# Expert weights of a two-layer attention and mixture-of-experts kernel: split once per layer and kept resident, with results added in memory

**Profile.** One profiled execution on the slowest core, in us unless ns is written; L12 is line 12 of the kernel. 1 busy time (PEld: TensorE's weight loads), 2 busy tenths in 40 slices (PEclk: granted clock), 3 DMA queues, 4 the chain that ended last, 5 costly groups with the idle time before them and its releaser, 6 DMA issues. The chain is left out here.

```text
span 2267.4 us, 50475 instructions
## 1 busy us (share of the span) xinstructions
PE 1901.6 (84%) x14492; PEld 1561.2 (69%) x14492; DVE 1757.4 (78%) x2925; ACT 1410.3 (62%) x2697; POOL 1437.6 (63%) x1712
## 2 busy tenths in 40 slices
PE   6999991069999999999994899999559989999991
PEld 5788881057777777777773677777448878777881
DVE  4788874369999999999983566666455579999994
ACT  3676661068788788788872566666322268888880
POOL 4777773757677667767764566666223348888881
PEclk9999996589999999999996999999779999999996
DMA  6511110220000000000004722211011121111116
GB/s 215 194 49 53 56 53 33 105 39 26 23 25 25 23 25 23 25 25 23 25 19 124 255 64 70 70 64 53 22 61 53 55 39 51 46 51 46 51 44 234
DMA packets 133200, 143.94 MB, mean 63 GB/s; under 512 B 30032, under 2 KB 117968, under 8 KB 133136
## 3 DMA queue, kind: packets, MB, share of 16 engines
q1 hardware_dynamic: 116144, 103.94, 15.3%
q0 software_dynamic: 12768, 35.01, 4.2%
q10 hardware_dynamic: 4224, 4.19, 0.5%
HBM read 77.30 MB, written 57.42 MB: 59 GB/s over the span
## 5 line engine op out<-in xcount | busy, mean ns | idle before, releaser
L54 DVE TENSOR_TENSOR f0r_wu_low<-W,f0r_wu_high 128x1024 fp32r<-128x1024 f32 x134 | 326.7, 2438 | 28.3 <-ACT f0r_wu_high L1410 28.3
L1556 POOL TENSOR_TENSOR f0r_wd_low<-W,f0r_wd_high 128x1024 fp32r<-128x1024 f32 x134 | 322.6, 2407 | 0.0
L1410 ACT CAST f0r_wg_high<-W 128x1024 fp32r x134 | 141.7, 1058 | 127.1 <-PEq L85 104.6
L1555 POOL TENSOR_TENSOR f0r_tock<-eps 128x1 f32<-128x1 f32 x134 | 62.3, 465 | 219.6 <-ACT f0r_wd_high L1410 217.5
L703 ACT COPY a_weightsT<-bank 128x512 f32<-128x512 f32 x256 | 147.6, 590 | 73.4 <-PE bank L870 70.4
L54 DVE TENSOR_TENSOR f0r_wg_low<-W,f0r_wg_high 128x1024 fp32r<-128x1024 f32 x134 | 162.2, 1211 | 13.6 <-ACT f0r_wg_high L1410 13.4
L1556 POOL TENSOR_TENSOR f1r_wd_low<-W,f1r_wd_high 128x1024 fp32r<-128x1024 f32 x71 | 170.0, 2394 | 0.0
L698 ACT ACTIVATE a_scores<-a_scores 128x512 f32<-128x512 f32 x256 | 161.5, 642 | 11.0 <-POOL a_scores L362 10.1
L54 DVE TENSOR_TENSOR f1r_wu_low<-W,f1r_wu_high 128x1024 fp32r<-128x1024 f32 x71 | 160.3, 2258 | 2.8 <-ACT f1r_wu_high L1410 1.1
L362 POOL TENSOR_TENSOR a_scores<-a_scores,a_mx 128x512 f32<-128x512 f32 x128 | 131.9, 1041 | 44.8 <-DVE a_mx L499 44.7
L870 PE MATMUL bank<-ident,a_scores 128*128 128x128 f32 x1024 | 155.5, 280 | 3.3 <-issue 3.0
(11 more groups left out here) (297 smaller groups left out, 6013.0 us busy)
## 6 DMA issues: line engine op xcount, KB each, us to landing
slots_in<-zeros SPq DMA_DIRECT2D x64, 258.0 KB, 3.0
W<-L_ffn_w SPq DMA_DIRECT2D x3, 4096.0 KB, 22.4
f1r_xin<-slots_in SPq DMA_DIRECT2D x71, 128.0 KB, 2.1
f0r_xin<-slots_in SPq DMA_DIRECT2D x67, 128.0 KB, 2.1
a_ctxT<-ctx SPq DMA_DIRECT2D x64, 128.0 KB, 2.2
X<-a_xw SPq DMA_DIRECT2D x64, 128.0 KB, 2.0
a_zin<-results SPq DMA_DIRECT2D x32, 256.0 KB, 2.8
W<-results SPq DMA_DIRECT2D x16, 512.0 KB, 10.3
```

What stands on the lines that cost most here:

```text
L54: return dve.tensor_tensor(out, whole, high.bitcast(F32), ALU.subtract)
L1410: act.copy(out, piece(which, u, e)).then_inc(w_high[which], 1)
L1555: pool.tensor_tensor(tock[:, slot:slot + 1], core.eps[:], core.eps[:], ALU.add)
L1556: pool.tensor_tensor(wd[1][:, slot], piece(2, u, e), wd[0][:, slot].bitcast(F32), ALU.subtract).then_inc(w_split[2], 1)
```

**Old kernel.**

- device time, median of 3: 2267.14 us (2266.89 to 2267.28)
- the profiled execution: its own time, its span: 2269.11 us, 2267.4 us
- TensorE busy, weight loads busy: 1901.6 us (84%), 1561.2 us (69%)
- VectorE, ScalarE, GpSimd busy: 1757.4 us (78%), 1410.3 us (62%), 1437.6 us (63%)
- mean granted clock of TensorE: 0.938
- low part of a gate piece on VectorE: 1.21 us
- low part of an up piece on VectorE: 2.44 us in the first layer, 2.26 us in the second
- low part of a down piece on GpSimd: 2.41 us
- high part of a piece on ScalarE: 1.06 us
- last store of a routed tile begins, last instruction ends: 2222.69 us, 2267.4 us

**Task.**

```python
x = x + attention0(layernorm(x), ctx)
x = x + ffn0(layernorm(x))          # 4 experts, hidden width 1024
x = x + attention1(layernorm(x), ctx)
x = x + ffn1(layernorm(x))          # 8 experts + 1 shared, hidden width 512
# one expert e on its tokens:
h = silu(x @ Wg[e]) * (x @ Wu[e])
out += gate[token, e] * (h @ Wd[e])
```

**Patch.** At the start of each layer's router and dispatch stages the whole set of expert weights is split into a high and a low part, in pieces of 128x1024, on ScalarE and VectorE; in the second layer part of this is done between the tiles of the shared expert and after its last one. The low part lies over the raw weights, and the high part of the down weights over `X`. The routed stage splits no weights: TensorE loads the expert's number into a register and reads its moving operand at an address from that register. The order of the three products is changed in gate and up, to high x high, high x low, low x high. Attention of the first layer and the shared expert write the residual rows to memory, and each routed tile is added to them there by an indirect DMA with an addition, one tile after the other. `finish`, and the addition of the two results in the second attention, are gone.

```diff
+    def experts(self, moe, part, which):
+        if which == 2 and part == 0:
+            flat = self.high_down[:].rearrange("p t d -> p (t d)")
+        elif which == 2:
+            flat = self.low_down[:]
+        else:
+            flat = (self.low if part else self.high)[:, which, :]
+        if which == 2:
+            return flat.rearrange("p (e c d) -> p e c d", e=moe.E, d=D)
+        return flat.rearrange("p (e c f) -> p e c f", e=moe.E, c=KC)
+    def pieces(self, down):
+        flat = lambda a: a.rearrange("p w s -> p (w s)")
+        if down:
+            trio = (flat(self.high_down[:]), self.low_down[:], self.raw_down[:])
+        else:
+            trio = (flat(self.high[:]), flat(self.low[:]), flat(self.raw[:]))
+        return lambda k: [a[:, bass.ds(k * PIECE, PIECE)] for a in trio]
...
+    def twins(self, one, other, shape, stack):
+        offset = -(-self.nc.sbuf_base // 32) * 32
+        tensor = self.sb(one[0], shape, stack, one[1])
+        return tensor, self.nc.alloc_sbuf_tensor_at(other[0], shape, other[1], offset=offset)
+    def rows_of(self, layer):
+        return self.sums[layer][0:self.nt * P, :].rearrange("(t p) d -> t p d", p=P)
...
+            def load_xz(t, p):
+                wait(sp, xnt_done, t - 1)
+                wait(sp, xb_ready, t - 1)
+                sp.dma_start(xz[:, p, :], before[t]).then_inc(xz_loaded[p], 16)
...
+                    sp.dma_start(core.rows_of(layer)[t], xw[:, p, :]).then_inc(x_kept[p], 16)
...
-            def add_results(t, p):
-                pool.wait_ge(z_loaded, 16 * (t + 1))
-                pool.tensor_tensor(zin[:, 0, :], zin[:, 0, :], zin[:, 1, :], ALU.add).then_inc(z_first, 1)
-                X_in_place()
-                wait(pool, xnt_done, t - 1)
-                pool.wait_ge(z_first, t + 1)
-                pool.tensor_tensor(xz[:, p, :], X[:, t, :], zin[:, 0, :], ALU.add).then_inc(z_added, 1)
...
+            if second:
+                for which in range(3):
+                    pool.wait_ge(shared_high, which + 1)
+                    rest(pool, core.shared(1, which), core.shared(None, which), core.shared(0, which))
...
+            if second:
+                act.wait_ge(shared_loaded, 48)
+                for which in range(3):
+                    act.copy(core.shared(0, which), core.shared(None, which)).then_inc(shared_high, 1)
+            act.wait_ge(core.experts_loaded, 48 * (moe.layer + 1))
+            for k in range(10 if second else 16):
+                high, low, raw = core.pieces(False)(k)
+                act.copy(high, raw).then_inc(core.high_ready[moe.layer], 1)
...
-        wg, wu = split("wg", [P, 2, KC, BANK]), split("wu", [P, KC, BANK])
-        wd = split("wd", [P, 2, 4, D])
...
+            def weight(which, u, e):
+                def moving(part, c):
+                    if not routed:
+                        return core.shared(part, which).rearrange("p (c f) -> p c f", f=D if which == 2 else BANK)[:, c, :]
+                    w = core.experts(moe, part, which)[:, bass.ds(e, 1)].squeeze(1)
+                    return w[:, 4 * u + c, :] if which == 2 else w[:, c, u * BANK:(u + 1) * BANK]
+                return moving
...
-            def gate(i, p, u):
+            def gate(i, p, u, e):
                 k, r = i * U + u, ring(p, u)
                 wait(pe, silu_done, k - 1)
-                product(Gb[r][:], of_x(p), [part[:, r if routed else 0] for part in wg], KC, True, True, (
-                    (0, 0, [(xt_high, i + 1)] + weights_there(w_high, 0, k)),
-                    (1, 0, [(xt_split, i + 1)]),
-                    (0, 1, weights_there(w_split, 0, k)))).then_inc(g_done, 1)
...
+                product(Yb[:, 0:D], lambda part, c: hT[part][:, c * P:(c + 1) * P], weight(2, u, e), 4,
                         u == 0, u == U - 1, (
-                            (0, 0, [(ht_high, k + 1)] + weights_there(w_high, 2, k)),
-                            (0, 1, weights_there(w_split, 2, k)),
-                            (1, 0, [(ht_split, k + 1)]))).then_inc(d_done, 1)
+                            (0, 0, ht_high, k + 1), (0, 1, None, 0), (1, 0, ht_split, k + 1))).then_inc(d_done, 1)
...
+                if routed and not p:
+                    later[1] = expert(i - 1) if within(i, 1, n + 1) else None
+                    later[0] = expert(i) if within(i, 0, n) else None
+                elif routed:
+                    later[1], later[0] = later[0], expert(i) if within(i, 0, n) else None
+                e, e_prev = later
...
+            def result(i, p):
                 dve.wait_ge(d_done, (i + 1) * U)
                 if not routed:
-                    dve.tensor_tensor(X[:, i, :], Yb[:, 0:D], X[:, i, :], ALU.add).then_inc(y_ready, 1)
+                    wait(dve, kept[p], 8 * (i - p))
+                    dve.tensor_tensor(y[:, p, :], Yb[:, 0:D], X[:, i, :], ALU.add).then_inc(y_ready, 1)
                     return
-                wait(dve, stored[p], stores)
+                wait(dve, added[p], 8 * (i - p))
...
+            def low(down, k, sem, count):
+                high, low, raw = core.pieces(down)(k)
+                dve.wait_ge(sem, count)
+                rest(dve, low, raw, high)
+            if routed:
+                over_tiles(dve, n, body)
+            else:
+                over_shared(dve, n, body, lambda k: low(False, k, core.high_ready[1], 10),
+                            lambda k: low(True, k, last_high, k + 1))
+                for k in range(10, 16):
+                    low(False, k, last_high, k - 2)
+                low(True, 7, last_high, 14)
...
+            def add(i, p):
+                wait(pool, turns, i - 1)
+                pool.wait_ge(y_ready, i + 1)
+                wait(pool, added[1 - p], 8 * (i + p))
+                pool.tensor_tensor(turn_taken[:, p:p + 1], core.eps[:], core.eps[:], ALU.add).then_inc(turns, 1)
+                pool.indirect_dma_start(out=core.sums[moe.layer], out_offset=bass.IndirectOffsetOnAxis(
+                    ap=index[:, p:p + 1], axis=0), in_=y[:, p, :], in_offset=None,
...
+def over_shared(eng, n, body, gate_up, down):
+    for i in range(4):
+        body(i, i % 2)
+    with eng.Fori(2, 12) as turn:
+        for p in (0, 1):
+            body(2 * turn + p, p)
+        gate_up(turn - 2)
+    with eng.Fori(12, n // 2 - 1) as turn:
+        for p in (0, 1):
+            body(2 * turn + p, p)
+            down(2 * turn + p - 24)
+    for i in range(n - 2, n + 1):
+        body(i, i % 2)
+        if i == n - 2:
+            down(6)
...
+        @block.scalar
+        def _(act):
+            act.wait_ge(ready, moe.nt)
+            for k in range(8):
+                high, low, raw = down(k)
+                act.copy(high, raw).then_inc(down_high, 1)
         @block.vector
         def _(dve):
             def normalise(t, r, turn):
                 wait(dve, sent[r], 32 * turn)
                 slot_rows(dve, core, moe, st, rows[:, r], t).then_inc(ready, 1)
+            def gate_up_low(k):
+                high, low, raw = gate_up(k)
+                dve.wait_ge(core.high_ready[0], 16)
+                rest(dve, low, raw, high)
             for r in range(R):
                 normalise(r, r, 0)
+            gate_up_low(0)
+            gate_up_low(1)
             with dve.Fori(1, moe.nt // R) as turn:
                 for r in range(R):
                     normalise(turn * R + r, r, turn)
+                gate_up_low(2 * turn)
+                gate_up_low(2 * turn + 1)
+            for k in range(8):
+                high, low, raw = down(k)
+                dve.wait_ge(down_high, k + 1)
+                rest(dve, low, raw, high)
         @block.gpsimd
...
-def finish(core, moe, out):
-    nt, T = moe.nt, 4
-    results = core.results[moe.layer][1:1 + 2 * nt * P, :].rearrange("(w t p) d -> w p t d", w=2, p=P)
-    Z = core.W[:, 0:2, 0:nt * D].rearrange("p w (t d) -> p w t d", d=D)
...
-        core.W = core.sb("W", [P, 3, size])
+        core.size = size
+        core.raw, core.low = core.twins(("raw", F32), ("low", F32R), [P, 2, size], stack)
+        core.raw_down, core.low_down = core.twins(("raw_down", F32), ("low_down", F32R), [P, size], stack)
+        core.X, core.high_down = core.twins(("X", F32), ("high_down", F32R), [P, nt, D], stack)
         core.slots_in = [nc.dram_tensor(f"slots_in{m.layer}", (m.tiles * P, ROW), F32).ap() for m in moes]
-        core.results = [nc.dram_tensor(f"results{m.layer}", (1 + 2 * nt * P + m.tiles * P, D), F32).ap() for m in moes]
+        core.sums = [nc.dram_tensor("sums0", (nt * P + P, D), F32).ap(), out]
...
-        finish(core, moes[1], out)
```

More of the change, by code:

```diff
@@ L66, in __init__, with shared @@
         self.nc, self.stack = nc, stack
[L68 to L77, removed]
+    def experts(self, moe, part, which):
[15 more added lines that the diff above has]
+        return lambda k: [a[:, bass.ds(k * PIECE, PIECE)] for a in trio]
+    def shared(self, part, which):
+        first = 2 * self.size // PIECE - 6
```

(156 more changed lines are left out.)

148 lines of the change are left out of this document (52 added, 96 removed).

**Effect.** Faster: a run takes 1.3% less time than it did.

The kernel after the change takes 2237.12 us (median of 4 runs, 2234.23 to 2243.47) against 2267.21 us before, measured on the same chip. The ratio is 0.9869 with a 95% interval of 0.9846 to 0.9891, so it is faster by 1.3%: 30 us where 77 us were forecast.

A forecast was written before the change was run, and what follows sets the result against it. The prediction took TensorE, held up by weight splitting, to bound the routed stages. It summed 2267 - 127 (stage gains and finish) + 20 (splitting with TensorE idle) + 30 (register work) = 2190 us, range 2130 to 2285 us.

The forecast's parts named there:

- what bound the routed stages: Routed stages: TensorE is held up by weight splitting; without it layer one gains 58 us and layer two 30 us.
- its floor: Routed stages: TensorE's time per unit without waiting, taken as 4.9 us in layer one, from a second-layer tile of 4.96 us.
- the end: End of the kernel: the finish, from 2228.56 to 2267.4 us, goes away, a gain of 39 us.
- the register work on TensorE: Routed units: loading the expert's number and forming 24 addresses, 0.7 us per unit, a fifth exposed, costs 30 us over 205 units.
- the preparation: After dispatch and the shared expert: some 15 pieces split with TensorE idle cost 20 us, partly under scatters that run anyway.
- the serial additions: Routed tiles: additions one after the other should fit within a tile's time, losing a few microseconds at the end.
- The rival: Routed stages: TensorE's own queue becomes the limit, all 0.7 us exposed in each of 205 units (144 us), giving 2304 us.

**Why the time fell by 30 us and not by 77.**

The main cause of the measured outcome: the change took TensorE's waits for the weight splitting away, and put in their place stalls nearly as large behind the loads of expert numbers into TensorE's registers. With the loads replaced by arithmetic on the loop counter, so that a tile may meet an expert that the router did not choose, and all else left, the kernel took 2140.13 us instead of 2237.12 us: the loads cost 97 us of the 117 us that the routed stages gain without them. The 20 us that are left of those, the 37 us from the end of the kernel, where the finish is gone, and the 28 us that the new preparation costs make 29 of the 30 us.

**Right: what bound the routed stages.** The forecast read from the profile that TensorE was held up by VectorE's splitting, and that it would run at its floor without it. Without the loads it does: in layer one the routed stage took 636.7 us instead of 717.0 us before the change, in layer two 346.4 instead of 383.0 us. That is 117 us where 88 were forecast; the floor is 4.74 us per unit in layer one (18.97 us for four), not the 4.9 us taken from a tile of the other layer. (The 600 us over 112 units that the forecast read are 5.36 us each, not 5.33; that moves its sum by 4 us.) The change also altered the order of the three products, and no run separates this from the splitting: the 117 us are the gain of both.

**Right: the end.** 39 us were forecast for the finish; the time from the last hidden transposes to the end fell from 49.6 to 13.0 us. What is left there is the last tile's work and the wait for the last two additions, one behind the other.

**Wrong in size, and this is the step that failed: the register work on TensorE.** The forecast priced 24 address moves per unit at 29 ns each, took a fifth as exposed, and put 30 us against the gain; it named the loads of the expert number but gave them no price of their own. The runs show the reverse. Address forming alone shows no stall at all, and the loads cost 97 us together with the addresses, 57 us by themselves, when their numbers are not used. With one of three loads per turn of two tiles removed, the kernel took 2200.23 us. So a load costs 0.44 to 0.53 us on average, as a late start of the tile behind it. The forecast took its price from a register move on another queue, and the trace of before held a nearer row: there other engines load the same expert numbers. Here is ScalarE's row (ACTq) of before, and then TensorE's of after (ns, min/median/max, with first and last start):

```profile
L1383 ACTq TENSOR_LOAD <-m_expert x208: 272/283/528, 466.4 to 2211.0; - x104
...
L1324 PEldq TENSOR_LOAD <-m_expert x206: 294/303/542, 484.5 to 2222.9; - x103
```

A load takes 0.30 us, ten times a move, and from one load to the next at the start of a turn it is 0.7 us (712.4 to 713.1 us in the trace), as the instructions that check the number and form the next address stand between them. An estimate from the row of before, three loads of 0.28 us in each of 69 turns and all of it exposed, is 58 us in place of the 30 us, and the sum would have been 2218 us.

The Trainium skill, "DMA: Bandwidth & Descriptors", section "Latency and other measured facts", gives a floor of about 600 ns for a `tensor_load`. The trace does not agree, and it decides: its loads last 303 ns in the median.

With what was measured in place of the forecast's terms, the sum is 2267 - 117 - 37 + 28 + 97 = 2238 us. The gain of the routed stages was put 29 us too low and the register work 67 us too low; that the two errors partly cancel, so that the forecast missed by only 47 us, is luck.

**Wrong in size: the preparation.** 20 us were forecast for the pieces split with TensorE idle. In the profiled executions the routed stage of layer one begins 15.9 us later, and the stretch of the shared expert is 11.8 us longer. One part of this is not TensorE's waiting for weights but GpSimd's: beside VectorE's subtractions a scatter took 12.09 us instead of 0.96 us in the profiled execution after the change, and in others four scatters took 1.96 us each. With the subtractions replaced by memsets the scatters took 0.96 us, and the kernel 2231.76 us. The Trainium skill, "SBUF — State Buffer", section "Who interferes with whom", says that a VectorE instruction with two inputs in SBUF contends with a GpSimd instruction that reads SBUF; the rows of these scatters name the tiles that they read (d_rows and m_slot). The traces agree in so far as memsets left the scatters at 0.96 us; they do not show why some executions lost 12 us at once and others 1 us in each of four scatters, nor that the shared access is the cause.

**Right: the serial additions.** They were said to fit within a tile's time, and they did not set the pace: an addition landed 3.8 us after its issue (median), and after the change GpSimd waited for an earlier addition 3 times in the 71 tiles of layer two. The margin is thin: without the loads, at 4.86 us a tile in layer two, it waited 9 times, 23.3 us in all.

**The rival** that was named, TensorE's own queue becoming the limit, was the right place and the wrong item: it put the time at 2304 us through the addresses, and it was the loads that took most of the gain back.

Why loads and addresses together cost 40 us more than loads alone, the traces show in part: at the start of a turn the stretch from the first load to the gate is 1.7 us with and without address forming, but with it the load begins only 0.4 us before the matmuls ahead of it are done, and without it 0.7 us before. What holds the queue back there was not isolated.

**What to carry to other kernels.**

When work moves to the busiest engine, price the instructions that its queue has to wait for, not only those that it has to run: a value loaded into a register at the head of a loop body stalled TensorE here by about 0.5 us per load on average, while address arithmetic between matmuls hid completely as long as there were no loads. Look in the trace for the same instruction on any engine before pricing it by another one. Where the value follows from the loop counter, the load can go; to keep it in a register from the tile before, or to load it well ahead of its use, was not tried here. And when a wait is removed, measure the turn of the loop and not the wait: the old wait went to 0.0 us here while the turn fell only from 21.38 to 20.90 us.

**What the runs showed of the hardware.**

A load of one number into a register on TensorE's queue took 0.30 us (median of 206) and cost 0.44 to 0.53 us of exposed time on average, three in a turn of two tiles, also where the number was not used (57 us in all). Forming the addresses of 48 matmuls per tile in layer one, some 32 register instructions, cost nothing that the trace shows once the loads were gone. A loop's jump back on TensorE, with a branch of 0.21 to 0.22 us, cost nothing either without loads: the gates then start 0.46 to 0.47 us after the start of the last four products at every tile of the loop.

Indirect DMA with an addition into device memory landed after 3.7 to 4.4 us (median 3.8 us) in layer two, where the plain indirect stores before landed after 2.4 to 4.6 us (median 3.3 us).

In two of four profiled executions one GpSimd scatter was held for 12.1 us beside VectorE's subtractions of two tensors, in the other two, four scatters took 1.96 us there and two kept to 0.96 us; with memsets in their place all scatters at that point took 0.96 us.
